# A graph attention layer on one core: si's row by way of DRAM, features_b three batches ahead, a new order of head, alphas and last stores

## The chip, the cores and the metric

The kernel runs on one core of a Trainium2 chip. The metric is the device time of one execution in microseconds (us). The engines are named as the profile names them: PE is TensorE's matmul side, PEld its weight loads, DVE is VectorE, ACT is ScalarE, POOL is GpSimd, and SP is SyncE, which here only issues DMAs.

## The reference

There are 16 batches of 512 nodes with 256 features; adj is 512 x 512 for each. All is float32.

```python
Xw = X @ Wv + bv
sj = Xw @ aw[:d, 0]
si = Xw @ aw[d:, 0]
e = leaky_relu(sj[:, None, :] + si[:, :, None] + ab[0], 0.2)
alpha_matrix = A * exp(e)
transition = alpha_matrix / (alpha_matrix.sum(-1, keepdims=True) + 1e-12)
H, Xk = 0, X
for k in range(3):
    H = H + Xk @ Wk[k] + bk[k]
    Xk = transition @ Xk
out = layernorm(x + relu(H))
```

The kernel multiplies the weights in first: it makes x Wk[0] (called xw0, with the two columns for sj and si beside it), x Wk[1] (xw1) and x Wk[2] (g2), and then H = xw0 + transition (xw1 + transition g2).

## The kernel before, in words

A batch is cut into NT = 4 tiles of 128 nodes. Every product is made of three matmuls, since each operand is split into a high part (rounded to float32r) and a low part (the rest): high x high, high x low, low x high. So each stage on PE needs a cast on ACT (high) and a subtraction on DVE or POOL (low) beforehand.

The stages of a batch n, by their names in the code: x is transposed (turn_x on DVE, for the first two batches turn_natural on PE) and split (high_x, low_x). features_b(n, t) (L343) makes xw0 with sj and si, 24 matmuls for the four tiles; keep_xw0 on DVE (L633) takes it out of PSUM. spread_si(n) (L362) is four transposes on PE that put si along the free axis into the PSUM bank si_ps, the same on all partitions. From there ACT makes leaky (L499) and exponential, tile by tile; adj is transposed on DVE (turn_adj, L619) and multiplied in (make_alpha, L644: tiles 0 and 1 on DVE, 2 and 3 on POOL), then split (high_alpha, low_alpha). features_a(n, t) (L348) makes g2 and xw1, split by high_g2 on ACT (L493, two copies) and low_g2 on DVE (L638). hop1 (L372) and hop2 (L389) are 48 matmuls each for the four tiles. leave_hop1, leave_hop2 and add_residual are DVE's part after a hop. Last come deviate and normalise on ACT, with small POOL operations between, and the store.

The order is written out by hand, engine by engine, with a semaphore for each kind of step. On PE, iteration(b) is: hop1(b, 0), spread_si(b+1), hop1(b, 1 to 3), features_a(b+1), and then hop2(b, t) in turn with features_b(b+2, t). feat_ps has one bank for each tile, which features_b and features_a use in turn: features_b(n) waits for low_g2 of the batch before, features_a(n) for keep_xw0 of the same batch. In iteration(b) ACT runs leaky and exponential of b+1 between high_g1 of b, then, tile by tile, high_g2 and high_alpha of b+1 (L553 to L555), then normalise, high_x of b+3 and deviate. DVE runs turn_adj and leave_hop1, then turn_x, low_g2 and make_alpha in turn (L718 to L727), then leave_hop2, add_residual and keep_xw0 for each tile.

All loads of x and adj and all stores are issued by SP in one order (L293 to L324): in iteration b the adjacency of b+3 (next_a), x of b+5 (next_x), the store of b-1, and x_res (x in the layout of the residual) of b+2. Each is four DMAs, one for 32 partitions, and each waits for the buffer to be free. In the head SP loads x_res of the first batch and Wk[2], Wk[1], while ACT issues aw, Wv, Wk[0] (L566 to L568), bv and ab. warm_up (L419) is a string of matmuls on zeros, 7, 4 and 5 of them (WARM_UPS). The head of PE ends with begin_hop1 (L427), which runs features_b of the second batch and the first three tiles of hop1 of the first batch in turn:

```python
for j in range(NT):
    features_b(SECOND, j)
    for t in range(HOP_BANKS):
        hop1(FIRST, t, (j,))
spread_si(SECOND)
```

The last batch is stored by SP in three steps (L314 to L322): the tiles 0 and 1 together, then tile 2, then tile 3, four DMAs each. The tiles 0 and 1 are normalised by ACT, 2 and 3 by DVE (L753 to L757).

Of the kernel before, what the change touches and what calls it, by code (L numbers as in the profile page):

```python
# [14 lines left out]
WARM_UPS = (7, 4, 5)  # L15
# [11 lines left out]
THIRD = batch(2)  # L27

# [7 lines left out]
def gnn_resnorm(nc, x, adj, Wv, bv, aw, ab, Wk, bk, out):  # L36
# [21 lines left out]
    with ExitStack() as ctx:  # L58
# [42 lines left out]
        xt_high = sb("xt_high", [P, 2, DT, N], F32R)  # L101
        xt_low = sb("xt_low", [P, 2, DT, N], F32R)
        at = sb("at", [P, NT, N])
        xw0 = sb("xw0", [P, 2, NT, WB])
# [4 lines left out]
        alpha = sb("alpha", [P, NT, N])  # L109
# [59 lines left out]
        si_spread = sem("si_spread")  # L169
        hop1_done = sem("hop1_done")  # L170
# [14 lines left out]
        feat_out = sem("feat_out")  # L185
# [13 lines left out]

        x_d = x.rearrange("b (k r) (q f) -> b q r k f", r=Q, q=NQ)  # L200
# [31 lines left out]
        def xw0_left(n, t):  # L232

            return FEAT_TILES * n.at + t + 1

        def g2_left(n, t):

            return FEAT_TILES * n.at + NT + t + 1
# [8 lines left out]
        def before_of(n):  # L247

            return Batch(n.at - 1, n.pair, n.slot)

# [8 lines left out]
        def _(sp):  # L259
# [12 lines left out]
            def next_x(b):  # L272

                sp.wait_ge(xt_turned, DT * (b.at + 2))
                load_x(batch(b.at + 5))
# [10 lines left out]

            def store(b):
# [15 lines left out]
            sp.wait_ge(xt_turned, DT)  # L303
            load_x(batch(4))
            for b in range(B):
                if b + 3 < B:
                    next_a(batch(b))
                if b + 5 < B:
                    next_x(batch(b))
# [5 lines left out]
            for q in range(NQ):  # L315
                sp.dma_start(out_d[LAST.at, q][:, :EARLY],
                             y[q * Q:(q + 1) * Q, LAST.slot, :EARLY]).then_inc(stored[LAST.slot], 16)
            for t in range(EARLY, NT):
                sp.wait_ge(last_normalised, t - EARLY + 1)
                for q in range(NQ):  # L320
# [3 lines left out]
            sp.wait_ge(stored[1], 16 * NQ * (B // 2 + NT - EARLY))  # L324
# [3 lines left out]
        def _(pe):  # L328
# [609 lines left out]
```

## Time and profile before

| | us |
|---|---|
| median of 3 runs (lowest, highest) | 359.39 (359.33, 359.94) |
| the profiled execution, its own time | 359.44 |
| its span, first to last instruction | 357.6 |
| PE busy | 341.5 (95%), 2406 matmuls |
| DVE, ACT, POOL busy | 267.0, 252.3, 245.9 |
| mean granted clock of PE | 0.978 of full |

The span is what the profile's rows are counted from; 1.8 us of the execution's own time lie around it. Busy time adds up instruction lengths and says nothing about which engine sets the end: for that the waits and the chain of work that ended last are read. PE's matmuls are pipelined, so a row's length is longer than the step from one start to the next; where steps are counted, starts are compared.
### The profile page before, as it was taken

The page shows a single profiled execution, that of the slowest core. Times are in us where ns is not written, and L with a number is a line of the kernel's source. Part 1 is how long each engine was busy: PE and PEld are TensorE (multiplying, and loading weights), DVE is VectorE, ACT ScalarE, POOL GpSimd, SP SyncE. Part 2 cuts the span into 40 slices and gives each one's busy share as a digit, 9 for nine tenths or more (in the row PEclk, how much of TensorE's full clock was granted, in tenths as well). Part 3 has the DMA queues.
Part 4 walks back from the last instruction along what each step waited for, and adds up shares of the span by engine and source line. Part 5 has one row for each costly group of instructions (what it writes and reads, how often), then busy time and mean ns, then how long its engine had stood idle before and what let it go on. Part 6 is the DMA issues. An engine that isn't in the chain of part 4 may idle for free.

```text
span 357.6 us, 6930 instructions
## 1 busy us (share of the span) xinstructions
PE 341.5 (95%) x2406; PEld 318.4 (89%) x2406; DVE 267.0 (75%) x676; ACT 252.3 (71%) x603; POOL 245.9 (69%) x280
## 2 busy tenths in 40 slices
PE   7979998999999999999999999999999999999990
PEld 5769897998989999998989999898999999898980
DVE  2586778696987879696877879697786969586781
ACT  2392768686878788686888878686878868677831
POOL 2444496877869686877869687786869687755621
PEclk9698999999999999999999999999999999999997
DMA  7999662949577484948568494957654364040222
GB/s 201 194 183 163 116 88 85 152 119 159 120 129 126 119 128 108 177 118 143 113 135 135 110 135 119 168 126 129 110 133 71 105 107 118 2 110 10 60 61 59
DMA packets 83095, 42.41 MB, mean 119 GB/s; under 512 B 33007, under 2 KB 82931, under 8 KB 83060
## 3 DMA queue, kind: packets, MB, share of 16 engines
q1 hardware_dynamic: 82464, 41.44, 61.0%
q10 hardware_dynamic: 564, 0.53, 0.6%
q8 instruction: 19, 0.31, 0.4%
q14 instruction: 16, 0.13, 0.2%
q0 software_dynamic: 32, 0.00, 0.0%
HBM read 33.56 MB, written 8.39 MB: 117 GB/s over the span
## 4 chain that ended last, share of the span: by engine, by line
PE 86%; DVE 6%; ACT 3%; DMA 1%; issue 1%; SPq 0%; POOLq 0%; DVEq 0%; POOL 0%
PE feat_ps L338 12%; PE feat_ps L340 12%; PE feat_ps L339 11%; PE hop_ps L383 8%; PE hop_ps L385 8%; PE hop_ps L384 8%; PE hop_ps L399 7%; PE hop_ps L403 7%; PE hop_ps L400 7%; PE si_ps L368 2%; DVE alpha L649 1%; DMA x_res<-in_x_dram 1%; DVE y L689 1%; DVE h L679 1%; ACT expo L504 1%
## 5 line engine op out<-in xcount | busy, mean ns | idle before, releaser
L833 POOL TENSOR_TENSOR alpha_low<-alpha,alpha_high 128x512 fp32r<-128x512 f32 x64 | 84.5, 1343 | 29.2 <-ACT alpha_high L514 21.4
L338 PE MATMUL feat_ps<-w_high,xt_high 128*128 128x258 f32 (+1 forms) x256 | 87.7, 343 | 1.9 <-DVE xt_low L630 1.9
L340 PE MATMUL feat_ps<-w_high,xt_low 128*128 128x258 f32 (+1 forms) x256 | 87.6, 342 | 0.0
L339 PE MATMUL feat_ps<-w_low,xt_high 128*128 128x258 f32 (+1 forms) x256 | 87.3, 341 | 0.0
L383 PE MATMUL hop_ps<-g_high,alpha_high 128*128 128x258 f32 x256 | 74.3, 290 | 0.4 <-DVE g L666 0.4
L385 PE MATMUL hop_ps<-g_high,alpha_low 128*128 128x258 f32 x256 | 72.8, 284 | 0.0
L384 PE MATMUL hop_ps<-g_low,alpha_high 128*128 128x256 f32 x256 | 72.3, 283 | 0.0
L514 ACT CAST alpha_high<-alpha 128x512 fp32r<-128x512 f32 x61 | 38.5, 631 | 47.0 <-DVE alpha L649 47.0
L641 DVE TENSOR_TENSOR g_low<-feat_ps,g_high 128x256 fp32r<-128x256 f32 x64 | 27.1, 424 | 54.2 <-ACT xw L497 54.2
L399 PE MATMUL hop_ps<-g_high,alpha_high 128*128 128x256 f32 x240 | 67.3, 281 | 0.0
L400 PE MATMUL hop_ps<-g_high,alpha_low 128*128 128x256 f32 x240 | 67.1, 280 | 0.0
L820 POOL TENSOR_TENSOR g_low<-g,g_high 128x256 fp32r<-128x256 f32 x60 | 44.5, 742 | 32.8 <-ACT g_high L520 31.5
L403 PE MATMUL hop_ps<-g_low,alpha_high 128*128 128x256 f32 x240 | 67.0, 279 | 0.0
L504 ACT ACTIVATE expo<-si_ps,xw 128x512 f32<-128x512 f32 x64 | 43.6, 682 | 18.5 <-PE si_ps L368 18.5
L338 PEld LDWEIGHTS feat_ps<-w_high,xt_high 128*128 128x128 f32 x256 | 48.9, 191 | 7.6 <-issue 2.4
L340 PEld LDWEIGHTS feat_ps<-w_high,xt_low 128*128 128x128 f32 x256 | 49.0, 191 | 5.9
L339 PEld LDWEIGHTS feat_ps<-w_low,xt_high 128*128 128x128 f32 x256 | 48.9, 191 | 5.3
L383 PEld LDWEIGHTS hop_ps<-g_high,alpha_high 128*128 128x128 f32 x256 | 48.9, 191 | 0.6 <-DVE g L666 0.6
L384 PEld LDWEIGHTS hop_ps<-g_low,alpha_high 128*128 128x128 f32 x256 | 49.1, 192 | 0.0
L385 PEld LDWEIGHTS hop_ps<-g_high,alpha_low 128*128 128x128 f32 x256 | 48.7, 190 | 0.0
L400 PEld LDWEIGHTS hop_ps<-g_high,alpha_low 128*128 128x128 f32 x240 | 45.1, 188 | 0.7
L828 POOL TENSOR_TENSOR alpha<-at,expo 128x512 f32<-128x512 f32 x30 | 45.7, 1523 | 0.0
(86 smaller groups left out, 704.4 us busy)
## 6 DMA issues: line engine op xcount, KB each, us to landing
a_blk<-in_adj_dram SPq DMA_DIRECT2D x64, 256.0 KB, 5.3
x_res<-in_x_dram SPq DMA_DIRECT2D x64, 128.0 KB, 2.7
out_dram<-y SPq DMA_DIRECT2D x60, 128.0 KB, 2.2
x_blk<-in_x_dram SPq DMA_DIRECT2D x56, 128.0 KB, 4.5
w_raw<-in_L_gnn_Wk_dram SPq DMA_DIRECT2D x2, 256.0 KB, 6.3
wv_sb<-in_L_gnn_Wv_dram ACTq DMA_DIRECT2D x1, 256.0 KB, 4.0
w_raw<-in_L_gnn_Wk_dram ACTq DMA_DIRECT2D x1, 256.0 KB, 5.3
out_dram<-y SPq DMA_DIRECT2D x4, 64.0 KB, 1.7
```

The costliest lines, as they stand in the source:

```text
L338: pe.matmul(ps, xh, w_high[:, dt, c0:c1], start=(dt == 0), stop=False)
L339: pe.matmul(ps, xh, w_low[:, dt, c0:c1], start=False, stop=False)
L340: mm = pe.matmul(ps, xl, w_high[:, dt, c0:c1], start=False, stop=(dt == DT - 1))
L383: pe.matmul(ps[:, 0:D + 2], ah, g2_high[:, j, :], start=(j == 0), stop=False)
L384: pe.matmul(ps[:, 0:D], ah, g2_low[:, j, :], start=False, stop=False)
L385: mm = pe.matmul(ps[:, 0:D + 2], al, g2_high[:, j, :], start=False, stop=(j == NT - 1))
L399: pe.matmul(ps, ah, g1_high[:, j, :], start=(j == 0), stop=False)
L400: pe.matmul(ps, al, g1_high[:, j, :], start=False, stop=False)
L403: mm = pe.matmul(ps, ah, g1_low[:, j, :], start=False, stop=(j == NT - 1))
L504: act.activation(expo[:, j, :], si_ps[:, :], ACT.Prelu, bias=xw0[:, n.slot, j, SJ:SJ + 1], alpha=SLOPE).then_inc(leaky_done, 1)
L828: pool.tensor_tensor(alpha[:, j, :], at[:, j, :], expo[:, j, :], ALU.mult).then_inc(late_alpha_made, 1)
L833: pool.tensor_tensor(alpha_low[:, n.slot, j, :], alpha[:, j, :], alpha_high[:, n.slot, j, :].bitcast(F32), ALU.subtract).then_inc(alpha_sp ...
```

## The change

From the fourth batch on (SPREAD_BY_PE = 3) si takes another way: DVE turns the si column with one 32 x 32 block transpose (turn_si) into si_block, SP writes 16 of its rows to a small DRAM tensor (write_si) and reads them back on all partitions (read_si) into si_row, and leaky reads that instead of si_ps. spread_si stays for the first three batches. features_b runs three batches ahead instead of two; the second iteration makes up for it with features_b of the fourth batch ahead of features_a. The x buffers and xw0 get three slots, x is loaded and split a batch earlier, and the tile alpha is dropped: the product is written over expo, so that leaky waits until low_alpha has read it. On DVE make_alpha of tiles 0 and 1 comes ahead of low_g2, and ACT's casts follow suit. In the head Wv and Wk[0] are loaded by SP behind x_res, warm-ups are 6, 4 and 3, turn_natural of the second batch comes after two tiles of features_a instead of three, and DVE's and ACT's order there is new. The last batch is stored by SP and ACT, two DMAs each for the tiles 0 and 1 and two each for 2 and 3.

```diff
-WARM_UPS = (7, 4, 5)
+WARM_UPS = (6, 4, 3)
+SLOTS = 3
+SPREAD_BY_PE = 3
+def x_step(b):
+    return 3 if b == 0 else 4
+def b_step(b):
+    return 2 if b == 0 else 3
...
+        def store_last(engine, queue, tiles):
+            for q in range(queue * NQ // 2, (queue + 1) * NQ // 2):
+                engine.dma_start(out_d[LAST.at, q][:, tiles],
+                                 y[q * Q:(q + 1) * Q, LAST.slot, tiles]).then_inc(stored[LAST.slot], 16)
...
+            def write_si(m):
+                sp.wait_ge(si_turned, m.at - SPREAD_BY_PE + 1)
+                sp.dma_start(si_d[m.slot].rearrange("(t q c) -> q t c", q=NQ, c=Q),
+                             si_block[::Q // NT, :]).then_inc(si_written, 16)
+            def read_si(m):
+                sp.wait_ge(si_written, 16 * (m.at - SPREAD_BY_PE + 1))
+                sp.wait_ge(leaky_done, NT * m.at)
+                sp.dma_start(si_row[:, :], si_d[m.slot].partition_broadcast(P)).then_inc(si_loaded, 16)
...
             load_res(FIRST)
+            sp.dma_start(wv_sb[:, :, :], wv_d).then_inc(wv_loaded, 16)
+            sp.dma_start(w_raw[:, :, WA:WA + D], wk_d[0]).then_inc(w0_loaded, 16)
...
                 if b + 3 < B:
                     next_a(batch(b))
-                if b + 5 < B:
-                    next_x(batch(b))
+                if b == SECOND.at:
+                    next_x(FIFTH)
+                if m and m.at >= SPREAD_BY_PE:
+                    write_si(m)
+                    read_si(m)
+                if next_to(b, x_step(b)):
+                    next_x(next_to(b, x_step(b)))
                 if b:
                     store(batch(b - 1))
...
-            for t in range(EARLY, NT):
-                sp.wait_ge(last_normalised, t - EARLY + 1)
-                for q in range(NQ):
-                    sp.dma_start(out_d[LAST.at, q][:, t],
-                                 y[q * Q:(q + 1) * Q, LAST.slot, t]).then_inc(stored[LAST.slot], 16)
+            store_last(sp, 0, slice(0, EARLY))
+            sp.wait_ge(last_normalised, NT - EARLY)
+            store_last(sp, 0, slice(EARLY, NT))
...
             def features_b(n, t):
-                if n.at:
-                    pe.wait_ge(feat_out, g2_left(before_of(n), t))
+                if n == SECOND or n == THIRD:
+                    pe.wait_ge(g2_out, tile_of(batch(n.at - 1), t))
+                if n == FOURTH:
+                    pe.wait_ge(xw0_kept, tile_of(THIRD, t))
+                if n.at > FOURTH.at:
+                    pe.wait_ge(g2_out, tile_of(batch(n.at - 2), t))
...
             def features_a(n, t):
-                pe.wait_ge(feat_out, xw0_left(n, t))
+                if n.at < THIRD.at:
+                    pe.wait_ge(xw0_kept, tile_of(n, t))
+                elif n != LAST:
+                    pe.wait_ge(xw0_kept, tile_of(batch(n.at + 1), t))
+                else:
+                    pe.wait_ge(g2_out, tile_of(batch(n.at - 1), t))
...
                     hop1(b, 0)
-                    if n:
+                    if b == SECOND:
                         spread_si(n)
                     hop1(b, 1)
                     hop1(b, 2)
                     hop1(b, 3)
+                if b == SECOND:
+                    for t in range(NT):
+                        features_b(FOURTH, t)
...
+                    if j == 0:
+                        act.wait_ge(si_loaded, 16 * (n.at - SPREAD_BY_PE + 1))
+                    si = si_row[:, :]
+                if n.at:
+                    act.wait_ge(alpha_split, NT * (n.at - 1) + j + 1)
...
-                    for t in range(NT):
-                        high_g2(n, t)
-                        high_alpha(n, t)
+                    high_alpha(n, 0)
+                    if b == SECOND:
+                        high_x(FIFTH, 0)
+                        high_x(FIFTH, 1)
+                    high_alpha(n, 1)
+                    high_g2(n, 0)
+                    high_g2(n, 1)
+                    high_g2(n, 2)
+                    high_alpha(n, 2)
+                    high_g2(n, 3)
+                    high_alpha(n, 3)
...
-                if x:
-                    turn_x(x, 0)
-                low_g2(n, 0)
-                make_alpha(n, 0)
-                if x:
-                    turn_x(x, 1)
-                low_g2(n, 1)
-                make_alpha(n, 1)
+                make_alpha(n, 0)
+                if b == SECOND:
+                    turn_x(FIFTH, 0)
+                    turn_x(FIFTH, 1)
+                    for t in range(NT):
+                        keep_xw0(FOURTH, t)
+                    turn_si(FOURTH)
+                make_alpha(n, 1)
+                if x and b != SECOND:
+                    turn_x(x, 0)
+                low_g2(n, 0)
+                low_g2(n, 1)
+                if x and b != SECOND:
+                    turn_x(x, 1)
                 low_g2(n, 2)
                 low_g2(n, 3)
...
+                if m and m != THIRD:
+                    turn_si(m)
...
-            for j in range(NT):
-                turn_adj(FIRST, j)
-                make_alpha(FIRST, j)
...
+            turn_adj(FIRST, 0)
+            turn_adj(FIRST, 1)
+            make_alpha(FIRST, 0)
+            high_alpha(FIRST, 0)
+            turn_adj(FIRST, 2)
+            make_alpha(FIRST, 1)
+            high_alpha(FIRST, 1)
+            low_x(SECOND, 0)
+            low_x(SECOND, 1)
+            low_g2(FIRST, 0)
+            low_g2(FIRST, 1)
+            turn_adj(FIRST, 3)
...
```

## Rows read from the trace of the kernel before

**Rows 1.** The waits: engine, line, releaser: us in total, times, longest.

```profile
PE si_ps L368 <- DVE xw L635: 2.2, 2, 1.6
PE feat_ps L338 <- DVE xt_low L630: 1.9, 1, 1.9
...
ACT alpha_high L514 <- DVE alpha L649: 47.0, 31, 2.1
```

**Rows 2.** Busy time of PE, PEld, DVE, ACT, POOL in one middle batch; clock.

```profile
198.15:218.49 20.34, 20.34 (x150) 19.23 (x149) 16.13 (x41) 15.74 (x38) 15.69 (x17) 1.00 0.70 131
```

**Rows 3.** Timeline of PE around a spread, and at the end of hop1.

```profile
218.21 0.28 PE L385 MATMUL hop_ps<-g_high,alpha_low 128*128 128x258 f32 x1
218.33 0.60 PE L368 MATMUL si_ps<-ident,xw 128*128 128x128 f32 x4
...
218.89 0.28 PE L384 MATMUL hop_ps<-g_low,alpha_high 128*128 128x256 f32 x1
...
223.08 0.39 PE L338 MATMUL feat_ps<-w_high,xt_high 128*128 128x512 f32 x1
```

**Rows 4.** The chain that ended last, head: start, us, what.

```profile
19.61 0.70 DVE alpha L649
...
21.41 1.28 DVE alpha L649
...
25.45 0.42 DVE g_low L641
25.86 0.61 DVE xt_low L630
```

**Rows 5.** Timeline of SP in the same middle batch: the adjacency.

```profile
203.02 1.90 SPq L266 DMA_DIRECT2D a_blk<-in_adj_dram  x4
```

**Rows 6.** The page's DMA issues: number, size of one, us from issue to landing.

```profile
a_blk<-in_adj_dram SPq DMA_DIRECT2D x64, 256.0 KB, 5.3
...
out_dram<-y SPq DMA_DIRECT2D x60, 128.0 KB, 2.2
```

**Rows 7.** Timeline of PE in the head.

```profile
7.38 1.76 PE L358 MATMUL hop_ps<-ident,x_res 128*128 128x128 f32 x8 [0.61 <-DMA x_res<-in_x_dram]
...
11.07 2.50 PE L425 MATMUL feat_ps<-warm 128*128 128x512 f32 x5
13.37 0.42 PE L338 MATMUL feat_ps<-w_high,xt_high 128*128 128x258 f32 x1
...
17.46 0.65 PE L368 MATMUL si_ps<-ident,xw 128*128 128x128 f32 x4 [0.52 <-DVE xw L635]
...
26.61 0.36 PE L338 MATMUL feat_ps<-w_high,xt_high 128*128 128x258 f32 x1 [1.94 <-DVE xt_low L630]
...
35.54 0.60 PE L368 MATMUL si_ps<-ident,xw 128*128 128x128 f32 x4
```

**Rows 8.** The first four DMAs of x_res: ns of an issue; starts; landing.

```profile
L270 SPq DMA_DIRECT2D x_res<-in_x_dram x4: 388/420/432, 0.7 to 2.1; - x4
...
DMA to landing us min/median/max: 2.3/3.9/5.1
```

**Rows 9.** The last quarter of the first batch's adjacency, the same columns.

```profile
L266 SPq DMA_DIRECT2D a_blk<-in_adj_dram x1: 2304/2304/2304, 5.6 to 5.6; - x1
...
DMA to landing us min/median/max: 10.2/10.2/10.2
```

**Rows 10.** One microsecond of the head, columns as in rows 2.

```profile
28.00:29.00 1.00, 1.00 (x8) 1.00 (x8) 1.00 (x4) 0.56 (x1) 0.00 (x0) 0.61 0.15 42
```

**Rows 11.** Timeline of DVE: the last step of leave_hop1 in a middle batch.

```profile
223.67 0.48 DVE L666 SCALAR_TENSOR_TENSOR g<-hop_ps,inv_sum,xw 128x256 f32<-128x256 f32 x1
```

**Rows 12.** Timeline of SP: the last batch's stores.

```profile
350.57 1.74 SPq L316 DMA_DIRECT2D out_dram<-y  x4
352.36 3.69 SPq L321 DMA_DIRECT2D out_dram<-y  x8
```

**Rows 13.** Timeline of DVE: the last batch's tiles 2 and 3 normalised.

```profile
350.86 0.74 DVE L755 TENSOR_SCALAR y<-y,moments,inv_std 128x256 f32<-128x256 f32 x2 [1.09 <-POOL inv_std L851]
```

More of the change, by code:

```diff
@@ L27, with slot3 @@
 THIRD = batch(2)
+FOURTH = batch(3)
+FIFTH = batch(4)
+SLOTS = 3
+SPREAD_BY_PE = 3
+def slot3(n):
+    return n.at % SLOTS
+def x_step(b):
+    return 3 if b == 0 else 4
+def b_step(b):
+    return 2 if b == 0 else 3
 def after(engine, semaphore, count):
@@ L108, in gnn_resnorm @@
         expo = sb("expo", [P, NT, N])
-        alpha = sb("alpha", [P, NT, N])
         alpha_high = sb("alpha_high", [P, 2, NT, N], F32R)
@@ L468, in _ @@
             pe.wait_ge(wa_split, 1)
-            for t in range(NT - 1):
+            for t in range(NT):
                 features_a(FIRST, t)
-            turn_natural(SECOND)
-            features_a(FIRST, NT - 1)
+                if t == 1:
+                    turn_natural(SECOND)
             pe.wait_ge(ones_made, 1)
@@ L475, in _ @@
             for b in range(B):
-                iteration(batch(b), next_to(b, 1), next_to(b, 2))
+                iteration(batch(b), next_to(b, 1), next_to(b, b_step(b)))
         @block.scalar
@@ L489, in high_x @@
                 if dt == 0:
-                    after(act, featA_done, NT * (m.at - 1))
-                act.copy(xt_high[:, m.slot, dt, :], source).then_inc(xt_high_made, 1)
+                    after(act, featA_done, NT * (m.at - 2))
+                act.copy(xt_high[:, slot3(m), dt, :], source).then_inc(xt_high_made, 1)
             def high_g2(n, t):
@@ L513, in high_alpha @@
                 alphas_made(act, n, j)
-                act.copy(alpha_high[:, n.slot, j, :], alpha[:, j, :]).then_inc(alpha_high_made, 1)
+                act.copy(alpha_high[:, n.slot, j, :], expo[:, j, :]).then_inc(alpha_high_made, 1)
             def high_g1(b, t):
@@ L603, in _ @@
             for b in range(B):
-                iteration(batch(b), next_to(b, 1), next_to(b, 3), next_to(b, -1))
+                iteration(batch(b), next_to(b, 1), next_to(b, x_step(b)), next_to(b, -1))
             normalise(LAST, range(EARLY))
+            act.wait_ge(normalised, NT * LAST.at + EARLY)
+            store_last(act, 1, slice(0, EARLY))
+            act.wait_ge(last_normalised, NT - EARLY)
+            store_last(act, 1, slice(EARLY, NT))
         @block.vector
@@ L805, in _ @@
             for b in range(B):
-                iteration(batch(b), next_to(b, 1), next_to(b, 2), next_to(b, 3))
+                iteration(batch(b), next_to(b, 1), next_to(b, b_step(b)), next_to(b, x_step(b)))
             finish_last()
@@ L913, in _ @@
             for b in range(B):
-                iteration(batch(b), next_to(b, 1), next_to(b, 3), next_to(b, -1))
+                iteration(batch(b), next_to(b, 1), next_to(b, x_step(b)), next_to(b, -1))
 _INS = ["x", "adj", "L0_gnn_Wv", "L0_gnn_bv", "L0_gnn_aw", "L0_gnn_ab", "L0_gnn_Wk", "L0_gnn_bk"]
```

109 lines of the change are left out of this document (60 added, 49 removed).

## The prediction

> **What bounds the kernel now.** I read the waits first, then the busy time of one batch in the middle, then single stretches. The list of waits shows TensorE (PE) waiting twice for long: 1.9 us for the low half of the second batch's x, and 2.2 us in two waits for VectorE's xw0, the longer 1.6 us [rows 1]; the code puts them ahead of the second batch's features_b and of the spreads in the first iterations. In a middle batch PE is busy for all of its 20.34 us, while VectorE, ScalarE and GpSimd have 16.1, 15.7 and 15.7 us of work [rows 2]. So from the third batch on, only an instruction taken from PE shortens a batch; ahead of that, and after PE's last matmul, the chain runs through other engines and the queues.
>
> **1. The spreads of si.** Between hop matmuls PE goes on every 0.12 us (218.21, 218.33). The four transposes of a spread begin at 218.33 and the second matmul behind them at 218.89: 0.56 us, of which one matmul is 0.12, so a spread costs 0.44 us [rows 3]. There are 16; those of the first three batches stay, 13 go: 13 x 0.44 = **5.7 us**. PE's other work is the same in count; features_b of the fourth batch moves into the second batch's iteration, and the batch numbered 13 loses its own.
>
> What replaces them: one small transpose on VectorE, a write to DRAM and a read of 256 KB on SP's queue, per batch. The transpose has 128x32 elements; the nearest row is the 128x512 one, inside the 1.80 us of alpha, cast and transpose in [rows 4], so under 0.7 us. It lies in VectorE's 4.2 idle us per batch, behind the last keep_xw0, and costs nothing while VectorE stays ahead of PE; below, nothing can be gained by it. The write and the read add waits on SP: behind them stand next_x, the store and next_res. next_a issues from 203.02 to 204.92 [rows 5]. A quarter of the adjacency lands 5.3 us after its issue, a store 2.2 us [rows 6]. With the last quarter issued at about 204.5, it lands at 209.8, the small write behind it by 212.0, and the read, as large as a quarter, by 217.3. leaky wants the row when ScalarE is free for the next batch, about 218.4, where the spread gave it so far. I take 217.3: nothing on the path, 1.1 us to spare. The bounds: the write lands with the adjacency (2.2 us more to spare), or it costs a quarter's 5.3 us (2.0 us late; a rival below). x two batches ahead is asked for some 3 us later than now and used a batch later; a late store meets two buffers of y. leaky's other new wait, for the low_alpha that still reads the shared tile, is costed at nothing as GpSimd's 15.7 us fit into the batch [rows 2]; uncovered, it would hold all of ScalarE's order behind it, high_g1 first, and so hop2.
>
> **2. The head.** It has two gates in front of the alphas. First PE: it stood idle 0.61 us for x_res until 7.38, after eleven warm-ups; one fewer, at (13.37 - 11.07) / 5 = 0.46, frees it at 6.3 [rows 7]. Of the four quarters of x_res, issued from 0.7 to 2.1, the quickest landed 2.3 us after its issue and the slowest 5.1 [rows 8], with 512 KB on ScalarE's queue beside them. The change puts those two loads behind x_res on SP. Between 2.3 and 5.1 us for the last quarter (4.4 to 7.2) I take a landing before 6.3, as the quickest quarter is what a transfer with little beside it shows. So the transposes start 1.1 us earlier. By the Trainium skill (DMA: Bandwidth & Descriptors, Queues, rings and completion order) each DMA engine takes turns between the queues that have work, so x_res alone would come in like its quickest quarter; the spread of 2.3 to 5.1 us agrees with that. If instead SP's own backlog made them slow, x_res comes as before, and the sum is 1.1 us smaller.
>
> With two of the five later warm-ups gone (0.9 us) features_b starts at 11.4 instead of 13.37, the spread at 15.5 instead of 17.46, and the first alpha, 2.15 us behind it (19.61), can start at 17.6 [rows 4, 7]. The second gate is the adjacency: its last quarter, issued at 5.6, took 10.2 us [rows 9], so it lands at 15.8 whatever the order, as the same bytes lie ahead of it; two transposes at 0.68 (1.80 less 0.70 and 0.42, below) take that to 17.1. The later one counts, 17.6.
>
> From there VectorE does alpha, cast and transpose (1.80, from 19.61 to 21.41), alpha (1.28), cast (taken as 0.42, as low_g2), the two halves of the second x (2 x 0.61) and low_g2 (0.42) [rows 4]: 5.1 us, so features_b of the second batch starts at 22.7. So far it starts at 26.61, after the 1.9 us wait, and the 60 matmuls of that group (24, and 36 of hop1) take till 35.54, 8.93 us where 60 x 0.12 is 7.2 [rows 7]: the granted clock was 0.61 from 28 to 29 us [rows 10], on the way from 2.4 to 1.2 GHz, after PE had been idle. I take the gap in front as about 1 us instead of over 2 and the clock as kept, so PE is done at 29.9, **5.6 us** earlier. The moved turn_natural costs nothing: it only stands two tiles earlier. The Trainium skill (TensorE: Matmul & The Clock Gate, Part 1) has the slow clock as the default that activity releases, at a moment that varies between runs; the rows agree as far as a fall after an idle stretch goes, and by that page 1.7 us stay in doubt here.
>
> **3. The order of alphas and g2.** ScalarE waits 47.0 us in 31 waits for VectorE's alphas, 1.5 us each, two per batch [rows 1], because each cast of an alpha stands behind a g2 copy and each alpha behind a low_g2. With both alphas first, low_g2 is done up to 3 us earlier, and what follows (leave_hop2, keep_xw0) keeps up with PE. In the middle PE does not wait for it [rows 2], so there it is worth nothing. In the first iteration it ended in the 1.6 us wait of the third batch's spread [rows 1]; that goes: **1.6 us**. Next late there is PE's own features_b.
>
> **4. A new wait.** In the second iteration features_a must wait until keep_xw0 has emptied the bank of the fourth batch. PE has 24 x 0.12 = 2.9 us of features_b to do from T, the end of hop1 (T = 223.08 in a later batch [rows 3]). VectorE ends leave_hop1 at 224.15, T + 1.07 [rows 11], then alpha (0.7), two transposes of x (2 x 0.68) and one keep_xw0 (0.42): T + 3.6. PE waits **0.7 us**, once (nothing, if VectorE is earlier; 1.3, if the alpha takes the 1.28 us that it took beside GpSimd). Behind it wait g2 and hop2.
>
> **5. The last stores.** SP issues four DMAs from 350.57 to 352.31 and eight until 356.05 [rows 12], 0.44 and 0.46 each. VectorE has the second half ready at 350.86 + 0.74 = 351.60 [rows 13]. Now each of two queues issues two, then two: 350.57 + 0.87 = 351.4, and from 351.65 to 352.57. The last landing follows as before, **3.5 us** earlier (2.6, if ScalarE's issues cost twice SP's).
>
> **Sum.** 5.7 + 5.6 + 1.6 - 0.7 + 3.5 = 15.7 us. The profiled execution took 359.44 us (span 357.6), the median of the runs is 359.39: 343.7 us.
>
> **Rivals.**
> - *The head gives less.* x_res comes as late as before (1.1 us), the clock falls again (1.7 us): 344.8 to 346.5. For it: both are read from one execution, and the clock did fall after a gap. Against: the gap is halved.
> - *PE is relieved and the batch stays 20.3 us long*, as another engine's loop then sets it: the 5.7 us are lost, 349.4. For it: VectorE's work is 16.1 of 19.9 us and its pieces wait for other engines. Against: in a middle batch PE has no gap at all [rows 2].
> - *Slower.* si's row comes too late for leaky: the write costs a full 5.3 us behind the adjacency, the read lands at 220.4, 2.0 us after 218.4, in each of 13 batches: 26 us, 369.7. It decides from 15.7 / 13 = 1.2 us of lateness on, that is if the row lands after 219.6. Against: the write is small, and its wait is counted from the last quarter's landing.
>
> **Numbers.** Forecast 0.58, a smaller head 0.27, the unchanged batch 0.07, si late 0.04; 0.04 for more than the sum. The low end takes the new wait as nothing (0.7), the adjacency as the gate (0.5), the second alpha at 0.7 (0.6) and ends a little under that, 341.0; the high end adds the clock, x_res and 0.9 us of the tail, 347.5. That leaves out the last three cases. A change of 0.2% (0.7 us) is about what a measurement of this kernel can tell from none: faster 0.95, same 0.01, slower 0.04.
>
> **What would show it.** A period of 19.9 us with no PE wait; 13 spreads fewer; features_b of the second batch near 22.7 and a granted clock of 1.00 from then on; a PE wait for keep_xw0 of about 0.7 us in the second iteration; SP's and ScalarE's last issues over by 352.6 less the shift. A wait of leaky for the DRAM read in every batch, or a period that stays, would make it wrong.

## The result, and the profile after

The changed kernel takes 344.66 us (median of 4 runs, 342.71 to 347.06), the kernel before 359.66 beside it (4 runs, 359.33 to 360.66): a ratio of 0.9585, 95% interval 0.9526 to 0.9644. The forecast was 343.7 in a range of 341.0 to 347.5. No execution lies near that median: two took 342.71 and 343.02 us, two 346.31 and 347.06. The profiled execution took 346.31 us, with a span of 344.5.

Between fixed points of the two traces the 13.1 us from 359.44 to 346.31 divide without a rest: 3.0 up to the second batch's spread (35.54, now 32.51), 1.4 from there to the third batch's spread (55.48, now 51.06), 5.7 from there to the last batch's first h (344.43, now 334.33), 3.0 from there to the end of the span (13.17 us, now 10.17). The first line below is the busy time of PE, PEld, DVE, ACT and POOL in one middle batch, from one first matmul of features_a to the next, with the clock.

```profile
198.72:218.61 19.89, 19.89 (x146) 18.78 (x145) 16.93 (x42) 16.09 (x39) 15.62 (x18) 1.00 0.69 146
```

The batch is shorter by 0.45 us than in [rows 2], and PE still has no gap. The waits of PE, and one of ACT (us in total, times, longest):

```profile
ACT alpha_high L575 <- DVE expo L728: 2.1, 2, 1.5
...
PE feat_ps L476 <- POOL warm L988: 1.3, 1, 1.3
PE si_ps L419 <- DVE xw L706: 0.8, 2, 0.5
...
PE hop_ps L434 <- DVE g L745: 0.4, 1, 0.4
PE feat_ps L380 <- DVE xw L706: 0.2, 1, 0.2
```

Both long waits of PE in [rows 1] are gone, and ACT's 47.0 us have become 2.1. The last line is the forecast's new wait for keep_xw0: 0.2 us, at 59.11, behind the third batch's spread; the 5.7 us above are what is left after it. The new way of si is seen on SP's queue in the same batch:

```profile
198.72 1.91 SPq L293 DMA_DIRECT2D a_blk<-in_adj_dram  x4
200.67 0.52 SPq L318 DMA_DIRECT2D si_nodes<-si_block  x1
206.16 0.34 SPq L325 DMA_DIRECT2D si_row<-si_nodes  x1
```

The read waits 5.5 us for the write, and lands 3.6 us after its issue, at 209.8. leaky of that batch starts at 213.74, so the row lies ready 3.9 us early (forecast: 1.1). Now PE in the head, to be read beside [rows 7]:

```profile
1.32 2.93 PE L476 MATMUL feat_ps<-warm 128*128 128x512 f32 x6 [1.32 <-POOL warm L988]
4.18 2.07 PE L461 MATMUL si_ps<-aw_sb,ones 1*128 1x512 f32 x2
6.18 2.08 PE L476 MATMUL feat_ps<-warm 128*128 128x512 f32 x4
8.06 1.91 PE L409 MATMUL hop_ps<-ident,x_res 128*128 128x128 f32 x8
...
13.34 0.42 PE L380 MATMUL feat_ps<-w_high,xt_high 128*128 128x258 f32 x1
...
17.96 0.65 PE L419 MATMUL si_ps<-ident,xw 128*128 128x128 f32 x4 [0.52 <-DVE xw L706]
...
25.26 0.36 PE L380 MATMUL feat_ps<-w_high,xt_high 128*128 128x258 f32 x1
...
32.51 0.60 PE L419 MATMUL si_ps<-ident,xw 128*128 128x128 f32 x4
```

The transposes no longer wait for x_res, and yet they begin at 8.06, later than 7.38 in [rows 7]: the products with aw take 1.0 us each and four warm-ups 2.08, and the first 128x258 matmuls, from 13.34 on, still follow each other every 0.215 us, until the step falls to 0.12 at 15.7. The kernel before had the step of 0.215 where its granted clock stood at 0.50 (29 to 30 us); so PE ran at 1.2 GHz here and got to the transposes late. x_res itself came as the forecast had it (beside [rows 8], landing at most 3.6 us after the issue instead of 5.1):

```profile
L297 SPq DMA_DIRECT2D x_res<-in_x_dram x4: 396/419/468, 0.7 to 2.2; - x4
...
DMA to landing us min/median/max: 2.4/2.9/3.6
```

The second batch's features_b and hop1 now take 32.51 - 25.26 = 7.25 us instead of 8.93; the clock did not fall there. The tail, on SP's and ACT's queues, beside [rows 12]:

```profile
340.46 1.86 SPq L275 DMA_DIRECT2D out_dram<-y  x4
...
340.47 1.91 ACTq L275 DMA_DIRECT2D out_dram<-y  x4
```

### The profile page after: what moved, and what is told of

It is laid out like the page before. It is cut to its first block, busy times and chain, and to the rows that moved or that the text cites. A ratio compares the mean times of both kernels' runs of the same rounds, so it can differ in the third digit from the quotient of the medians.

```text
span 344.5 us, 6868 instructions
## 1 busy us (share of the span) xinstructions
PE 335.0 (97%) x2351; PEld 311.3 (90%) x2351; DVE 274.4 (80%) x689; ACT 256.9 (75%) x603; POOL 245.2 (71%) x280
## 4 chain that ended last, share of the span: by engine, by line
PE 94%; DVE 4%; issue 1%; POOLq 0%; POOL 0%; DVEq 0%
PE feat_ps L380 13%; PE feat_ps L381 13%; PE feat_ps L382 13%; PE hop_ps L434 8%; PE hop_ps L436 8%; PE hop_ps L435 8%; PE hop_ps L451 8%; PE hop_ps L454 8%; PE hop_ps L450 8%; PE feat_ps L476 2%; PE hop_ps L409 1%; DVE h L758 1%; PE si_ps L461 1%; DVE at L695 1%; DVE y L768 1%
## 5 line engine op out<-in xcount | busy, mean ns | idle before, releaser
L929 POOL TENSOR_TENSOR alpha_low<-expo,alpha_high 128x512 fp32r<-128x512 f32 x64 | 85.4, 1358 | 8.6 <-DVE alpha_high L733 8.6
L380 PE MATMUL feat_ps<-w_high,xt_high 128*128 128x512 f32 (+1 forms) x256 | 87.5, 342 | 0.3 <-DVE xw L706 0.2
L381 PE MATMUL feat_ps<-w_low,xt_high 128*128 128x512 f32 (+1 forms) x256 | 87.3, 341 | 0.0
L382 PE MATMUL feat_ps<-w_high,xt_low 128*128 128x512 f32 (+1 forms) x256 | 87.3, 341 | 0.0
L434 PE MATMUL hop_ps<-g_high,alpha_high 128*128 128x258 f32 x256 | 72.7, 284 | 0.4 <-DVE g L745 0.4
L916 POOL TENSOR_TENSOR g_low<-g,g_high 128x256 fp32r<-128x256 f32 x60 | 51.6, 860 | 28.1 <-ACT g_high L581 28.0
L768 DVE SCALAR_TENSOR_TENSOR y<-h,x_res 128x256 f32<-128x256 f32 x64 | 59.9, 935 | 3.8
L586 ACT ACTIVATE squares<-y,total 128x256 f32<-128x256 f32 x60 | 30.6, 510 | 41.0 <-DVE y L768 39.8
L434 PEld LDWEIGHTS hop_ps<-g_high,alpha_high 128*128 128x128 f32 x256 | 48.4, 189 | 0.6 <-DVE g L745 0.6
L450 PEld LDWEIGHTS hop_ps<-g_high,alpha_high 128*128 128x128 f32 x240 | 45.0, 188 | 0.7
```

The source lines that it names most:

```text
L380: pe.matmul(ps, xh, w_high[:, dt, c0:c1], start=(dt == 0), stop=False)
L381: pe.matmul(ps, xh, w_low[:, dt, c0:c1], start=False, stop=False)
L382: mm = pe.matmul(ps, xl, w_high[:, dt, c0:c1], start=False, stop=(dt == DT - 1))
L434: pe.matmul(ps[:, 0:D + 2], ah, g2_high[:, j, :], start=(j == 0), stop=False)
L450: pe.matmul(ps, ah, g1_high[:, j, :], start=(j == 0), stop=False)
L768: dve.scalar_tensor_tensor(out=y[:, b.slot, t, :], in0=h[:, t % 2, :], scalar=0.0, in1=x_res[:, b.slot, t, :], op0=ALU.max, op1=ALU.add, a ...
```

## The experiments

All times are medians. The changed kernel again, seven warm-ups, none, and the spreads back on TensorE ran beside a kernel before of 359.29 us; the warm-ups in the gaps, the last stores, the order put back and the read issued last beside one of 359.83; the other four beside one of 359.52.

**The head: warm-ups.** First the changed kernel again, with no edit.

> The changed kernel unaltered, to see its executions once more; four gave 342.7, 343.0, 346.3 and 347.1 us. Theory A (the granted clock of the first warm-ups differs between executions): again two groups about 3.8 us apart, and where the profile's first spread of si starts near 17.9 us the products on aw run at 1.0 us each, where it starts near 14 to 15 us at 0.5 us each. Theory B (loads that land earlier or later): one broad group, and x_res or the adjacency lands later in the slow profile.

345.83 us (343.35 to 346.75, 6 runs), ratio 0.9617 [0.9580, 0.9654]. Three runs lie between 343.3 and 345.0, three at 346.7. The profiled one, of 346.75 us, bears out theory A only in part:

```profile
13.20 2.32 DVE L872 TENSOR_TENSOR dots<-dots 128x1 f32<-128x1 f32 x1
...
17.23 0.86 PE L419 MATMUL si_ps<-ident,xw 128*128 128x128 f32 x4 [1.92 <-DVE xw L706]
```

```profile
18.00:19.00 1.00, 1.00 (x4) 0.81 (x4) 0.39 (x1) 0.84 (x2) 0.00 (x0) 0.50 1.25 164
```

The products with aw take 1.0 us each again, but here the clock had risen before the last three warm-ups (0.96 us together, from 11.33 on, against 1.65 in the first profile). The spread is late because a VectorE addition, 0.16 us in the first profile, took 2.32, and behind PE's wait of 1.92 us the granted clock fell to 0.50 (last but two column of the last line). The second spread starts at 33.01. So a late head has more than one cause.

Next one more warm-up at the start:

```diff
-WARM_UPS = (6, 4, 3)
+WARM_UPS = (7, 4, 3)
```

> Seven warm-ups ahead of aw instead of six, as in the kernel before. Theory A (clock): a seventh keeps PE busy longer ahead of aw, so that the clock has risen in most executions: nearly all times between 342.5 and 344. Theory B (loads): one warm-up on PE changes nothing in the landings, so the times stay spread from 342.7 to 347, 0.2 to 0.4 us later.

345.98 us (343.41 to 346.65), ratio 0.9617 [0.9582, 0.9653]: two of six runs near 343.5, four between 345.7 and 346.7, so the seventh warm-up changes nothing that can be told. But its profiled execution, of 343.69 us, is one of the quick ones. PE in its head:

```profile
1.32 3.29 PE L476 MATMUL feat_ps<-warm 128*128 128x512 f32 x7 [1.32 <-POOL warm L988]
4.54 1.12 PE L461 MATMUL si_ps<-aw_sb,ones 1*128 1x512 f32 x2
5.59 1.20 PE L476 MATMUL feat_ps<-warm 128*128 128x512 f32 x4
6.63 1.11 PE L409 MATMUL hop_ps<-ident,x_res 128*128 128x128 f32 x8
...
13.93 0.65 PE L419 MATMUL si_ps<-ident,xw 128*128 128x128 f32 x4 [0.52 <-DVE xw L706]
...
29.92 0.60 PE L419 MATMUL si_ps<-ident,xw 128*128 128x128 f32 x4
```

Here the clock rose before 4.54: the same products take 0.5 us each and four warm-ups 1.20. The second spread starts at 29.92, where the forecast had 29.9. So the head gave 5.6 us in this execution, where the clock rose early, and 3.0 in the profiled one of the changed kernel, where it rose at 15.7. No quick execution of the changed kernel itself was profiled; that its two groups differ by the clock alone is not shown. Then no warm-ups at all:

```diff
-WARM_UPS = (6, 4, 3)
+WARM_UPS = (0, 0, 0)
```

> No warm-ups at all, 13 products on zeros less. Theory A (clock): PE runs at 1.2 GHz until deep in the first features_b in every execution, so there is one group, near the slow one of the changed kernel, 345 to 349 us. Theory B (loads): PE is free earlier, nothing else changes, and the times keep their two groups, at 342 to 347 us.

344.11 us (343.94 to 344.36, 6 runs), ratio 0.9581 [0.9556, 0.9606]: all six within 0.4 us, one group as theory A had it, but 1.7 below the changed kernel, quicker than that theory allowed. PE in its head:

```profile
2.52 2.04 PE L461 MATMUL si_ps<-aw_sb,ones 1*128 1x512 f32 x2 [2.52 <-DMA aw_sb<-in_L_gnn_aw_dram]
5.75 1.95 PE L409 MATMUL hop_ps<-ident,x_res 128*128 128x128 f32 x8 [1.19 <-DMA x_res<-in_x_dram]
...
15.05 0.65 PE L419 MATMUL si_ps<-ident,xw 128*128 128x128 f32 x4 [0.52 <-DVE xw L706]
...
30.66 0.60 PE L419 MATMUL si_ps<-ident,xw 128*128 128x128 f32 x4
```

Everything up to the transposes runs at the low rate, and features_b behind them until 13.5, but no warm-up is in its way. PE was idle up to 2.52 and for 1.19 us ahead of 5.75, and into these gaps a later kernel put two warm-ups each:

```diff
-WARM_UPS = (6, 4, 3)
+WARM_UPS = (2, 2, 0)
```

> The changed kernel with warm-ups only where TensorE was idle without any: two ahead of the products with aw, two ahead of the transposes, none later. Theory A (what warm-ups cost is the work that they hold up, and these hold up none): 343.0 to 344.1 us, as the clock rises no later than without them (features_b of the first batch took 0.215 us a matmul there, 0.12 would start the second batch's spread up to 0.7 us earlier), and all runs in one group. Theory B (warm-ups early in the program bring the two groups whatever their place): runs both near 343.5 and near 346.5, a median of 345 or more.

343.59 us (343.32 to 344.35, 4 runs), ratio 0.9553 [0.9515, 0.9591], the lowest median of all and all runs in one group, as theory A had it. Its interval overlaps that of the changed kernel, whose quickest runs are as quick, and the 0.5 us below the kernel without warm-ups are too little to tell. What is gained is that the executions of 346 to 347 us do not come, neither in these four runs nor in the five of a later kernel with the same head (344.08 to 344.96). Whether the place of the warm-ups does it or their smaller number was not separated.

**The spreads.** Back on TensorE for every batch, without the DRAM route:

```diff
-SPREAD_BY_PE = 3
+SPREAD_BY_PE = 16
...
-                    write_si(m)
-                    read_si(m)
...
-                    if b == SECOND:
+                    if n:
                         spread_si(n)
...
-                    turn_si(FOURTH)
...
-                if m and m != THIRD:
-                    turn_si(m)
```

> All 16 spreads of si on PE again, without turn_si, the write and the read; everything else as changed. Theory of the prediction: 13 x 0.44 = 5.7 us slower than the changed kernel, a period of 20.33 us instead of 19.89. Rival (the period is shorter because of the new order of alphas and g2): under 2 us slower and a period near 19.9 to 20.0 us.

351.14 us (348.60 to 351.79), ratio 0.9762 [0.9726, 0.9797], 5.3 above the changed kernel. Two spreads, one batch apart, on PE's timeline:

```profile
195.78 0.60 PE L416 MATMUL si_ps<-ident,xw 128*128 128x128 f32 x4
...
216.09 0.60 PE L416 MATMUL si_ps<-ident,xw 128*128 128x128 f32 x4
```

The period is 20.31 us again, 0.42 more than 19.89, and 13 times that is 5.5, as the forecast had it.

Three of the next (stores, order, latest read) start from the kernel without warm-ups (344.1 us), since its runs agree best.

**The last stores** on SP alone, in three steps:

```diff
-            store_last(sp, 0, slice(0, EARLY))
-            sp.wait_ge(last_normalised, NT - EARLY)
-            store_last(sp, 0, slice(EARLY, NT))
+            for q in range(NQ):
+                sp.dma_start(out_d[LAST.at, q][:, :EARLY],
+                             y[q * Q:(q + 1) * Q, LAST.slot, :EARLY]).then_inc(stored[LAST.slot], 16)
+            for t in range(EARLY, NT):
+                sp.wait_ge(last_normalised, t - EARLY + 1)
+                for q in range(NQ):
+                    sp.dma_start(out_d[LAST.at, q][:, t],
+                                 y[q * Q:(q + 1) * Q, LAST.slot, t]).then_inc(stored[LAST.slot], 16)
...
-            act.wait_ge(normalised, NT * LAST.at + EARLY)
-            store_last(act, 1, slice(0, EARLY))
-            act.wait_ge(last_normalised, NT - EARLY)
-            store_last(act, 1, slice(EARLY, NT))
```

> Made on the kernel without warm-ups (344.1 us, its runs within 0.4 us), with the last batch's stores put back on SP alone, in three steps of four DMAs. Theory A (the tail gave what the two traces show between the last batch's first h and the end of the span, 13.17 against 10.17 us): 344.1 + 3.0 = 347.1 us, within 346.7 to 347.6, and SP's last issue ends 3.5 us later than in the changed kernel. Theory B (part of the shorter tail is the earlier normalising, and the second queue gives less): 345.0 to 346.0. The forecast's own term was 3.5: 347.6.

346.77 us (346.19 to 347.57), ratio 0.9633 [0.9586, 0.9679]: 2.7 more. From the last batch's first h (332.55) to the end of the span it takes 13.25 us, against 10.17: 3.1.

```profile
338.68 1.74 SPq L363 DMA_DIRECT2D out_dram<-y  x4
340.46 3.69 SPq L368 DMA_DIRECT2D out_dram<-y  x8
```

From the first h to the end of the issues it is 344.15 - 332.55 = 11.60 us here, and 342.38 - 334.33 = 8.05 in the changed kernel: 3.55, as the forecast had it. The last half microsecond goes in the landing: from the last issue's end to the end of the span it is 1.65 us here and 2.1 there, where two queues land their last stores together, each of 64 KB instead of 32. Which of the two makes them land later was not tried; four stores of 64 KB on SP alone took 1.7 us here.

**The order of alphas and g2**, put back in every iteration but the second:

```diff
-                make_alpha(n, 0)
...
-                make_alpha(n, 1)
-                if x and b != SECOND:
-                    turn_x(x, 0)
-                low_g2(n, 0)
-                low_g2(n, 1)
-                if x and b != SECOND:
-                    turn_x(x, 1)
+                    if x:
+                        turn_x(x, 0)
+                    low_g2(n, 0)
+                    make_alpha(n, 0)
+                    if x:
+                        turn_x(x, 1)
+                    low_g2(n, 1)
+                    make_alpha(n, 1)
...
+                        for t in range(NT):
+                            high_g2(n, t)
+                            high_alpha(n, t)
```

> Made on the kernel without warm-ups, with low_g2 ahead of the alphas on VectorE and each high_alpha behind its high_g2 on ScalarE again, in every iteration but the second. Theory A (the order only removed the wait of the third batch's spread): that wait comes back with 1.4 to 1.6 us, the period stays 19.89, the time is 345.5 to 345.7 us. Theory B (without the spreads on TensorE the order is also what keeps VectorE ahead in the middle): TensorE waits for VectorE in the middle batches too, the period is over 20.0, the time over 347. Theory C (the wait went with the earlier head, not with the order): within 0.3 us of 344.1.

349.04 us (348.55 to 349.50), ratio 0.9696 [0.9651, 0.9741]: 4.9 more, three times what the forecast gave to the order. PE's waits, and two batches:

```profile
PE hop_ps L450 <- DVE h L762: 2.3, 2, 1.2
PE si_ps L419 <- DVE xw L710: 2.2, 2, 1.7
```

```profile
178.00:197.86 19.86, 19.86 (x147) 18.75 (x146) 15.84 (x42) 15.59 (x38) 15.66 (x17) 1.00 0.71 146
218.00:238.15 20.15, 20.15 (x147) 18.83 (x145) 16.13 (x42) 15.87 (x39) 15.64 (x17) 1.00 0.67 136
```

The 1.7 is the third batch's spread again: 1.4 us from the second spread on. In the middle VectorE's round, its own waits included, takes 20.14 us (the first two lines below, one batch apart) and PE's 19.89, so VectorE falls behind by 0.25 us a batch. From 197.86 on a weight load of hop1 waits for leave_hop1 in each of four batches (last line), and these are 0.25 us longer: 1.0.

```profile
155.51 0.48 DVE L749 SCALAR_TENSOR_TENSOR g<-hop_ps,inv_sum,xw 128x256 f32<-128x256 f32 x1
...
175.65 0.48 DVE L749 SCALAR_TENSOR_TENSOR g<-hop_ps,inv_sum,xw 128x256 f32<-128x256 f32 x1
...
236.61 0.19 PEld L434 LDWEIGHTS hop_ps<-g_high,alpha_high 128*128 128x128 f32 x1 [0.21 <-DVE g L749]
```

And 2.3 us are waits for leave_hop2 in the iterations of the batches numbered 13 and 14 (at 309.39 and 327.86), which have no features_b between the tiles of hop2, so that PE comes to VectorE's banks sooner. That is 4.7 of 4.9: theory A's wait and, from 197.86 on, theory B's. In [rows 2] PE's batch was 20.34 us, longer than 20.14; that fits with a PE that waits for nothing there. The same order as the only change to the kernel before:

```diff
...
-                if x:
-                    turn_x(x, 0)
-                low_g2(n, 0)
                 make_alpha(n, 0)
+                make_alpha(n, 1)
                 if x:
-                    turn_x(x, 1)
+                    turn_x(x, 0)
+                low_g2(n, 0)
                 low_g2(n, 1)
-                make_alpha(n, 1)
+                if x:
+                    turn_x(x, 1)
```

> The kernel before with one part of the change alone: the alphas of tiles 0 and 1 ahead of low_g2 on VectorE, and ScalarE's casts in the changed kernel's order, in every iteration. Theory A (the order's worth alone is the 1.6 us wait of the third batch's spread, which goes): 1.4 to 1.6 us below the kernel before, a period of 20.34 as before; the further 3.5 us that the order was worth in the changed kernel come only with the spreads gone from TensorE. Theory B (the order is worth as much here, 4.9 us): 354.5. Theory C (nothing, as the wait has another cause in the head of before): the time of the kernel before.

358.00 us (356.21 to 359.19, 12 runs), ratio 0.9962 [0.9940, 0.9985]: 1.5 us less, 0.5 to 2.2 by the interval. The second of PE's waits for xw0 falls from 1.6 to 0.3 (third batch's spread, second row; the 1.4 belongs to the first batch):

```profile
PE si_ps L368 <- DVE xw L640: 1.7, 2, 1.4
...
53.82 0.65 PE L368 MATMUL si_ps<-ident,xw 128*128 128x128 f32 x4 [0.26 <-DVE xw L640]
```

Theory A held here: the order is worth 1.5 us on the kernel before, and 4.9 in the changed one.

**How late si's row may be.** The read issued last in SP's iteration (no warm-ups):

```diff
                     write_si(m)
-                    read_si(m)
...
                 if b + 2 < B:
                     next_res(batch(b))
+                if m and m.at >= SPREAD_BY_PE:
+                    read_si(m)
```

> Made on the kernel without warm-ups, with the read of si's row issued behind next_res, last in SP's order of an iteration: the row would land about 5 us after ScalarE is free for leaky (in the changed kernel it lands 3.9 us ahead of that). Theory A (the forecast's rival, whose price is the lateness in each of 13 batches): about 13 x 5 = 65 us, near 409 us. Theory B (behind leaky there is slack, and only the loop of the queue, the read, four leaky and exponential, and hop2 sets the period): the period is 21 to 23, the time 358 to 385 us. Theory C (the alphas are made so far ahead that nothing waits): 344.1, the period 19.89.

372.77 us (371.46 to 374.17), ratio 1.0361 [1.0311, 1.0411]: slower than the kernel before, but by less than half of the lateness.

```profile
ACT expo L566 <- DMA si_row<-si_nodes: 65.3, 13, 6.0
...
PE feat_ps L381 <- DVE g_low L721: 13.8, 11, 1.4
```

```profile
120.23:144.46 24.23, 22.39 (x146) 20.56 (x145) 15.71 (x42) 15.66 (x38) 15.86 (x17) 0.93 0.58 125
187.03:208.48 21.45, 20.14 (x146) 18.82 (x145) 15.58 (x42) 15.56 (x38) 16.00 (x17) 1.00 0.66 136
```

ACT waits 5.0 us for the row in each of 13 batches, and a batch grows by 28.7 / 13 = 2.2 on average, as theory B had it. Most batches take near 21.5 us, 1.6 more than 19.89 (second of the two batches shown): what comes late on PE there is the next features_b, which waits for low_g2 to empty its bank. Three take 22.7 to 24.2; in two of them the granted clock also fell behind that wait (0.93 in the first one shown). So of the 5.0 us some 3 do not reach PE. Then the read behind the store and ahead of next_res, with warm-ups in the gaps:

```diff
                     write_si(m)
-                    read_si(m)
...
                     store(batch(b - 1))
+                if m and m.at >= SPREAD_BY_PE:
+                    read_si(m)
```

> Made on the kernel with warm-ups only in the gaps (343.6 us), with the read of si's row behind the store and ahead of next_res. The read is issued some 5 us later than in the changed kernel, and lands 1 to 2.5 us after ScalarE is free for leaky. Theory A (the forecast's price, lateness times 13, decisive from 1.2 us on): 356 to 376 us. Theory B (of a late row the first 2.8 us are swallowed: with the read last ScalarE waited 5.0 us in each of 13 batches, and a batch grew by only 2.2): ScalarE waits 1 to 2.5 us a batch, the period stays 19.89, the time within 0.7 us of 343.6.

344.11 us (344.08 to 344.96), ratio 0.9589 [0.9557, 0.9620]. The row was not late as meant: x and the store no longer stand behind the read's wait, so SP reached it only some 3 us later than without the edit, the row landed about when ACT came free, and the period is 19.89. The longest of ACT's three waits for a row, 2.3 us, came near the end:

```profile
ACT expo L566 <- DMA si_row<-si_nodes: 3.8, 3, 2.3
...
PE hop_ps L435 <- POOL alpha_low L930: 0.4, 1, 0.4
```

PE waited 0.4 us, once, in hop1 of the last batch; beside the 343.59 without the edit that fits. So neither theory was put to the test: rows late by 1 to 2.5 us in every batch were not tried.

**The head: loads and order**, both on the kernel with warm-ups in the gaps. Wv and Wk[0] back on ACT's queue:

```diff
             load_res(FIRST)
-            sp.dma_start(wv_sb[:, :, :], wv_d).then_inc(wv_loaded, 16)
-            sp.dma_start(w_raw[:, :, WA:WA + D], wk_d[0]).then_inc(w0_loaded, 16)
...
             act.dma_start(aw_sb[:, :], aw.rearrange("e o -> o e")).then_inc(aw_loaded, 16)
+            act.dma_start(wv_sb[:, :, :], wv_d).then_inc(wv_loaded, 16)
+            act.dma_start(w_raw[:, :, WA:WA + D], wk_d[0]).then_inc(w0_loaded, 16)
```

> Made on the kernel with warm-ups only in the gaps (343.6 us), with the loads of Wv and Wk[0] back on ScalarE's queue. Theory A (they slow x_res down, as the forecast took it): the last quarter of x_res lands near 7.2 us instead of 5.4, the transposes begin 1.7 us later, the first spread near 16.3 instead of 14.75; of the spreads seen so far one at 15.97 still cost nothing in the second spread (30.5) and one at 16.99 cost 1 us, so 343.8 to 344.4 us. Theory B (SP's own backlog sets x_res, the two loads beside it matter little): x_res lands before 5.8, the time stays 343.6. Theory C (SP's order, shorter by two loads, brings the adjacency and the second x_res earlier, and these are the gate): below 343.2.

345.43 us (344.71 to 345.52), ratio 0.9612 [0.9581, 0.9643]: 1.8 more. x_res lands up to 5.1 us after its issue again, as in [rows 8], and the transposes wait for it until 7.39; the second spread starts at 31.87, 1.25 later than without the edit (30.62). That is theory A's gate, at more than its price.

```profile
L297 SPq DMA_DIRECT2D x_res<-in_x_dram x4: 391/418/431, 0.7 to 2.1; - x4
...
DMA to landing us min/median/max: 2.4/3.8/5.1
```

And the order of the head as before:

```diff
-            for t in range(NT):
+            for t in range(NT - 1):
                 features_a(FIRST, t)
-                if t == 1:
-                    turn_natural(SECOND)
+            turn_natural(SECOND)
+            features_a(FIRST, NT - 1)
...
-            turn_adj(FIRST, 0)
-            turn_adj(FIRST, 1)
-            make_alpha(FIRST, 0)
...
+            for j in range(NT):
+                turn_adj(FIRST, j)
+                make_alpha(FIRST, j)
...
```

> Made on the kernel with warm-ups only in the gaps (343.6 us), with the order of the head on TensorE, VectorE and ScalarE as before (turn_natural of the second batch after three tiles of features_a, one adjacency tile and alpha after another, low_x and low_g2 behind them). Theory A (the order of the head saves what stands between the first alpha and features_b of the second batch, 7.0 us before, 5.1 now): features_b of the second batch begins at 25 to 25.5 instead of 23.35, the time is 345.3 to 345.8, or 347 and over if TensorE's clock falls behind the longer gap. Theory B (the second x_res, which lands at 18.9, and the adjacency are the gate, and the order matters little): 343.6 to 344.2.

347.02 us (345.20 to 347.98), ratio 0.9657 [0.9621, 0.9692]: 3.4 more, as theory A had it with the clock falling. The wait of 1.94 us is back, and with it the fall of the clock (last but two column) that [rows 10] showed:

```profile
24.95 0.36 PE L380 MATMUL feat_ps<-w_high,xt_high 128*128 128x258 f32 x1 [1.94 <-DVE xt_low L701]
...
33.90 0.60 PE L419 MATMUL si_ps<-ident,xw 128*128 128x128 f32 x4
```

```profile
23.00:25.00 2.00, 0.07 (x2) 0.08 (x1) 1.97 (x5) 1.71 (x5) 1.04 (x1) 1.00 1.25 180
25.00:27.00 2.00, 2.00 (x12) 1.88 (x13) 1.97 (x4) 0.21 (x1) 0.23 (x1) 0.78 1.36 181
27.00:29.00 2.00, 2.00 (x12) 2.00 (x11) 1.94 (x5) 1.34 (x3) 1.52 (x2) 0.50 1.29 183
```

features_b begins 1.6 us later than without the edit (23.35), and the stretch from there to the second spread takes 8.95 us instead of 7.27: 1.7 for the clock. So the order of the head is worth 3.3 us between these two executions, half of it by the clock.

One table ties the head to the time. The starts are those of the first and second spread in the profiled execution:

| kernel | first | second | time | time less second |
|---|---|---|---|---|
| changed | 17.96 | 32.51 | 346.31 | 313.80 |
| changed, again | 17.23 | 33.01 | 346.75 | 313.74 |
| seven warm-ups | 13.93 | 29.92 | 343.69 | 313.77 |
| none | 15.05 | 30.66 | 344.36 | 313.70 |
| in the gaps | 14.75 | 30.62 | 344.35 | 313.73 |
| loads on ACT | 17.32 | 31.87 | 345.52 | 313.65 |
| old head order | 15.79 | 33.90 | 347.68 | 313.78 |

From the second spread on all seven take the same time within 0.15 us: executions differ in the head alone. After a first spread at 17.96 or 17.32 the second comes 14.55 us later; in the changed kernel again it takes 15.8, with the clock fallen in between, and with the old order of the head 18.1. After one at 13.93 to 15.05 it comes at 29.9 to 30.7, up to 16 us later: another gate takes over. In the execution without warm-ups VectorE waits 2.05 us there for the first adjacency, until 17.04, and TensorE for the second x_res until 19.25.

## Why the prediction was right, and where it was not

**Step 1, the spreads: right.** Forecast 5.7, the traces show 5.7 after a new wait of 0.2, and putting the spreads back cost 5.3 in the medians and 5.5 by the period. The DRAM route did better than my better bound (3.3 us to spare, measured 3.9): the write came in with the adjacency, and the read of 256 KB took 3.6 us where I had taken the 5.3 of [rows 6].

**Step 2, the head: the mechanism right, its size true of some executions.** x_res came early and the clock was kept. Taking back the loads costs 1.8 us (forecast 1.1) and the order 3.3. What failed is "one fewer, at 0.46, frees it at 6.3", read from one execution in which PE was already quick when it came to aw. In the profiled one of the changed kernel it was not, PE reached the transposes at 8.06, and the head gave 3.0 instead of 5.6. The profiled time lies in the range of the rival with the smaller head, but that one named x_res and a fall of the clock, and here it was the moment of its rise; in the second profiled execution, of 346.75, a fall did take part, behind a VectorE addition that stood in no term of the sum. By the Trainium skill (TensorE: Matmul & The Clock Gate, Part 1) the moment of the rise varies between runs; the traces agree, with the step still 0.215 us until 15.7 in one execution of the changed kernel and quick warm-ups from 11.33 on in another. The rule of the Trainium skill that DMA engines take turns between queues (DMA: Bandwidth & Descriptors, Queues, rings and completion order) agrees with the slowest quarter of x_res, 5.1 us with the loads on ACT's queue and 3.6 without. The median lies 1 us above the forecast because two of its four executions had a late head and two an early one; that it falls so near is luck.

**Step 3, the order: 1.6 forecast, 1.4 in the trace, 1.5 alone.** But "in the middle PE does not wait for it, so there it is worth nothing" was read from a PE that still had the spreads to do, 20.34 us a batch. With them gone PE needs 19.89, less than the 20.14 of VectorE's round in the old order, and the same order keeps 3.4 us more: without it the rival of the batch that stays long would have come true in part. The parts were summed as if they stood alone, and the sum held only because the change makes both.

**Step 4, the new wait: 0.7 forecast, 0.2 measured**, for VectorE came earlier than the sum of its rows.

**Step 5, the stores: 3.5 forecast, 3.0 in the trace, 2.7 to 3.1 by experiment.** The issues end 3.55 us earlier; the step left out that the last stores, larger and on two queues, land a half microsecond later.

**The sum: right with some luck.** In the quick execution with seven warm-ups the head gives 5.6, and with the 1.4, 5.7 and 3.0 of the other stretches that makes 15.7, the forecast's own sum; but the order came out 0.2 short and the stores 0.5 short, and the wait of 0.2 instead of 0.7, with a period shorter by 0.45 instead of 0.44, made up for them.

**The slower rival** had its place right and its price wrong. A late row does turn the change into a loss (372.77), but at 5.0 us late a batch loses 2.2, not 5.0. "1.2 us of lateness on" looks too early a point: one row 2.3 us late cost PE 0.4. Where the point lies was not measured.

## What to carry to other kernels

An edit that takes work from the engine that sets the pace also uses up the lead of the engines behind it: an order that was worth nothing there can then hold what was gained, so test the two together and not only alone. A late input does not cost its lateness, but what is left of it after the slack of everything between it and the engine that sets the pace, and what the clock loses if that engine then stands idle. Put warm-ups only where the engine is idle anyway: there they cost nothing, and elsewhere they stand ahead of real work in each execution whose clock has not yet risen.

## What was not expected of the hardware

In the head of the changed kernel the granted clock stands at 1.00 in every stretch up to 16 us, while the 128x258 matmuls from 13.34 to 15.7 follow each other every 0.215 us, against 0.12 later: the column does not tell the clock there, and the spacing is what to read. In three of the fourteen profiled executions one VectorE addition of 128x1 elements, 0.16 us elsewhere, took 2.3 us and held up the first spread: in the changed kernel again (the line is shown there), with the spreads back on TensorE, and with the order alone on the kernel before. All three are among the six executions with six or seven warm-ups at the start, and none among the eight with fewer; whether that is chance, and what held the addition, is open. So it is open too how much of the late heads is due to it and how much to the clock.
